# A new order of work in the last stage's tiles and at the end of the stage before

**Profiler page.** One profiled execution on the slowest core, in us unless ns is written; L12 is line 12 of the kernel. 1 busy time (PEld: TensorE's weight loads), 2 busy tenths in 40 slices (PEclk: granted clock), 3 DMA queues, 4 the chain that ended last, 5 costly groups with the idle time before them and its releaser, 6 DMA issues. The chain is left out here.

```text
span 1563.3 us, 27934 instructions
## 1 busy us (share of the span) xinstructions
PE 1385.0 (89%) x10097; PEld 1278.0 (82%) x10097; DVE 1042.4 (67%) x1880; ACT 879.8 (56%) x1526; POOL 271.2 (17%) x161
## 2 busy tenths in 40 slices
PE   5899979999999999997499999989979848788776
PEld 5899869999999999997488988978868737677665
DVE  5600138888888889887333556777978676787763
ACT  3423357687777776764333456757657655555423
POOL 2500014263353444242010010001000000000000
PEclk8999999999999999998699999999989978888888
DMA  7233221142142133215565487689968557434001
GB/s 230 81 121 121 107 76 55 54 135 107 54 134 92 69 115 127 107 54 162 109 182 134 135 228 216 176 249 255 259 193 233 214 188 267 151 123 166 21 1 54
DMA packets 76930, 217.00 MB, mean 139 GB/s; under 512 B 7040, under 2 KB 13504, under 8 KB 72768
## 3 DMA queue, kind: packets, MB, share of 16 engines
q1 hardware_dynamic: 70112, 176.28, 32.6%
q0 software_dynamic: 6752, 39.85, 11.8%
HBM read 131.69 MB, written 84.41 MB: 138 GB/s over the span
## 5 line engine op out<-in xcount | busy, mean ns | idle before, releaser
L67 PE MATMUL bank<-T_then_woT_then_measT_hi,fold_then_intT_hi 128*128 x768 | 220.7, 287 | 9.1 <-DVE fold_then_intT_lo L978 5.9
L68 PE MATMUL bank<-T_then_woT_then_measT_lo,fold_then_intT_hi 128*128 x768 | 217.8, 284 | 0.0
L69 PE MATMUL bank<-T_then_woT_then_measT_hi,fold_then_intT_lo 128*128 x768 | 217.8, 284 | 0.0
L67 PE MATMUL bank<-fold_then_intT_hi,attn_hi 128*128 128x512 f32 x384 | 153.5, 400 | 11.8 <-issue 10.1
L67 PE MATMUL bank<-q_then_out_parts,T_then_woT_then_measT_hi 128*128 128x256 f32 x512 | 150.0, 293 | 11.6 <-DMA q_then_out_parts<-attended 8.7
L67 PEld LDWEIGHTS bank<-T_then_woT_then_measT_hi,fold_then_intT_hi 128*128 128x128 f32 x768 | 147.8, 192 | 13.2 <-issue 6.6
L68 PE MATMUL bank<-fold_then_intT_lo,attn_hi 128*128 128x512 f32 x384 | 152.2, 396 | 0.0
L69 PE MATMUL bank<-fold_then_intT_hi,attn_lo 128*128 128x512 f32 x384 | 151.8, 395 | 0.0
L68 PEld LDWEIGHTS bank<-T_then_woT_then_measT_lo,fold_then_intT_hi 128*128 128x128 f32 x768 | 148.0, 193 | 0.0
L69 PEld LDWEIGHTS bank<-T_then_woT_then_measT_hi,fold_then_intT_lo 128*128 128x128 f32 x768 | 147.9, 193 | 0.0
L69 PE MATMUL bank<-q_then_out_parts,T_then_woT_then_measT_lo 128*128 128x256 f32 x512 | 146.2, 286 | 0.0
(11 more groups left out here) (255 smaller groups left out, 3752.7 us busy)
## 6 DMA issues: line engine op xcount, KB each, us to landing
attended<-oT_split SPq DMA_DIRECT2D x17, 2048.0 KB, 7.2
q_then_out_parts<-attended POOLq DMA_DIRECT2D x64, 512.0 KB, 9.4
carry<-states SPq DMA_DIRECT2D x34, 768.0 KB, 7.4
states<-z_out SPq DMA_DIRECT2D x32, 768.0 KB, 4.1
folded_weights<-fold_out SPq DMA_DIRECT2D x32, 384.0 KB, 2.3
carry<-folded_weights SPq DMA_DIRECT2D x32, 384.0 KB, 4.5
cosines_of_pairs<-cosines SPq DMA_DIRECT2D x34, 256.0 KB, 2.7
carry<-cosines_of_pairs SPq DMA_DIRECT2D x34, 256.0 KB, 3.8
```

The source lines that it names most:

```text
L67: nc.tensor.matmul(out, lh, rh, start=first, stop=False)
L68: nc.tensor.matmul(out, lh, rl, start=False, stop=False)
L69: return nc.tensor.matmul(out, ll, rh, start=False, stop=last)
```

**Timings so far.**

| | before |
|---|---|
| time, median of 3 runs | 1562.29 us (1561.72 to 1563.03) |
| profiled execution, its time | 1565.15 us |
| its span | 1563.3 us, 27934 instructions |
| mean granted TensorE clock | 0.942 |
| PE busy | 1385.0 us (89%) |
| DVE busy | 1042.4 us (67%) |
| ACT busy | 879.8 us (56%) |
| POOL busy | 271.2 us (17%) |

**Reference program.**

```python
attn_r = out_r @ Wo_r.T + bo_r
attn_i = out_i @ Wo_i.T + bo_i
R = einsum('bnd,ned->bne', attn_r, int_Wr) - einsum('bnd,ned->bne', attn_i, int_Wi)
I = einsum('bnd,ned->bne', attn_r, int_Wi) + einsum('bnd,ned->bne', attn_i, int_Wr)
Ri, Ii = R[:, :, None, :], I[:, :, None, :]
Rj, Ij = R[:, None, :, :], I[:, None, :, :]
phase = arctan2(Ii * Rj - Ri * Ij, Ri * Rj + Ii * Ij)
f = cos(phase) * strength[..., None]
sup_r = einsum('bijd,bjd->bd', f, R)
sup_i = einsum('bijd,bjd->bd', f, I)
norm = sqrt(sum(sup_r ** 2 + sup_i ** 2, axis=-1, keepdims=True) + 1e-8)
mr = (sup_r @ meas_Mr.T - sup_i @ meas_Mi.T) / norm
mi = (sup_r @ meas_Mi.T + sup_i @ meas_Mr.T) / norm
amp = sqrt(mr ** 2 + mi ** 2)
out = gelu(layernorm(amp @ post_W.T + post_b) * post_g + post_be)
```

**Change tried.** In stage_measure, measure and superpose are split by real and imaginary part, and TensorE's order per tile becomes superpose, turn of the amplitudes, first half of measure, last layer, second half. ScalarE's and VectorE's loops are rearranged accordingly: cosines and gains are made one tile ahead instead of two, the norm and the amplitude's root of tile t - 1 come at the head of tile t's turn, the negation is taken from the high part in SBUF, and the last layer's weights are turned in two halves around superpose(0). The wait for the post vectors moves behind the weights of tile 1. In stage_interact the order of the three products is (0, 1, 2), the wait for the turned weights is taken part by part, the measurement rows and the first tile's states, magnitudes and cosines are loaded earlier or in halves, and the work of the last step is interleaved anew on ScalarE and VectorE. The core of the diff:

```diff
-                if s == STEPS - 1:
+                if s == STEPS - 2:
                     sp.wait_ge(s_tf, turn_0(N))
                     for ri, src in enumerate((meas_r, meas_i)):
                         sp.dma_start(rows[:, ri], src.rearrange("(m p) d -> p m d", p=P)).then_inc(s_meas, 16)
-                if s == STEPS:
-                    first_tile_rest()
-                if s == STEPS:
-                    first_tile_cosines()
+                if s == STEPS - 1:
+                    first_tile_old()
                 if 2 <= s:
                     store_cosines(s - 2, 1)
-                if s == STEPS:
-                    post_rows()
+                if s == STEPS - 1:
+                    first_tile_mags()
                 if 1 <= s <= STEPS:
                     store_z(s - 1, 0)
                     load_others(s - 1, 1)
                 if s == STEPS - 1:
-                    first_tile_old()
+                    first_tile_cosines(0)
+                    first_tile_rest()
+                if s == STEPS:
+                    first_tile_cosines(1)
+                    post_rows()
...
-                pe.wait_ge(s_tlo, turn_0(n + 1))
...
+                        if q == 0 and t == 0:
+                            pe.wait_ge(s_tlo, turn_0(n) + max((nth + 1) * KD, n_t - 5 + nth))
...
+            s = STEPS
+            for nth in range(3):
+                attn_hi(s - 1, nth)
+            squares(s - 2, 1)
+            inverse_squares(s - 2, 0)
+            late_step(2)
+            meas_hi((4, 5))
+            k1(s - 1, 0)
+            logs(s - 2, 1)
+            root_inverses(s - 2, 1)
+            inverse_squares(s - 2, 1)
+            squares(s - 1, 0)
+            meas_hi((6, 7))
+            first_gains()
+            k1(s - 1, 1)
+            squares(s - 1, 1)
         @block.vector
...
             s = STEPS
             meas_lo((3,))
-            for nth in range(3):
-                attn_lo(s - 1, nth)
+            first_late_mag2()
+            attn_lo(s - 1, 0)
             state(s - 2, 1)
+            attn_lo(s - 1, 1)
             mag2(s - 2, 1)
+            attn_lo(s - 1, 2)
             meas_lo((4, 5))
             cosines(s - 2, 0)
             products(s - 2, 1, False)
-            first_late_mag2()
-            cosines(s - 2, 1)
             first_late_dots()
             first_late_cosine()
             state(s - 1, 0)
             meas_lo((6, 7))
-            first_gains()
             products(s - 1, 0, True)
+            cosines(s - 2, 1)
+            first_gains(range(4))
             state(s - 1, 1)
+            first_gains(range(4, 6))
             mag2(s - 1, 1)
+            first_gains(range(6, len(NEXT)))
...
+            load_mags(1)
             load_z(1)
-            load_mags(1)
             load_cosines(1)
             for i, v in enumerate(post_vectors):
                 sp.dma_start(vectors[:, i], v.partition_broadcast(P)).then_inc(s_vec, 16)
-            for t in range(1, TILES):
-                if t > 1:
-                    load_cosines(t)
-                if t + 1 < TILES:
-                    load_z(t + 1)
-                    load_mags(t + 1)
+            load_z(2)
+            load_mags(2)
+            for t in range(TILES - 1):
+                if t + 2 < TILES:
+                    load_cosines(t + 2)
+                if t + 3 < TILES:
+                    load_mags(t + 3)
+                    load_z(t + 3)
...
-            def measure(t):
-                pe.wait_ge(s_slo, RI * (t + 1))
-                at_least(pe, s_a2, RI * t)
-                for o, terms in enumerate((((0, 1), (1, 0)), ((0, 0), (2, 1)))):
-                    for i, (s, m) in enumerate(terms):
-                        if s == 2:
-                            pe.wait_ge(s_sneg, t + 1)
-                        for k in range(KD):
-                            mm = three(nc, banks[B_M + o][:], [v[:, s, k] for v in supT], [v[:, m, k] for v in mT],
-                                       i == 0 and k == 0, i == 1 and k == KD - 1)
-                            if i == 1 and k == KD - 1:
-                                mm.then_inc(s_mf, 1)
-                            if o == 0:
-                                norm_part(t, i * KD + k)
+            def measure(t, ri):
+                pe.wait_ge(s_slo, RI * t + ri + 1)
+                if ri == 0:
+                    at_least(pe, s_a2, RI * t)
+                for o, (s, m) in enumerate((((0, 1), (0, 0)), ((1, 0), (2, 1)))[ri]):
+                    if s == 2:
+                        pe.wait_ge(s_sneg, t + 1)
+                    for k in range(KD):
+                        mm = three(nc, banks[B_M + o][:], [v[:, s, k] for v in supT], [v[:, m, k] for v in mT],
+                                   ri == 0 and k == 0, ri == 1 and k == KD - 1)
+                        if ri == 1 and k == KD - 1:
+                            mm.then_inc(s_mf, 1)
+                        if o == 0:
+                            norm_part(t, ri * KD + k)
...
+            turn_post(0)
+            turn_post(1)
             pe.wait_ge(s_const, 3)
-            superpose(0)
-            pe.wait_ge(s_tlo, KD)
-            measure(0)
+            superpose(0, 0)
+            superpose(0, 1)
+            turn_post(2)
+            turn_post(3)
+            pe.wait_ge(s_tlo, 2)
+            measure(0, 0)
+            measure(0, 1)
             for t in range(1, TILES):
-                superpose(t)
+                superpose(t, 0)
+                superpose(t, 1)
+                if t == 1:
+                    pe.wait_ge(s_tlo, KD)
                 turn_amp(t - 1)
+                measure(t, 0)
                 last_layer(t - 1)
-                measure(t)
+                measure(t, 1)
             turn_amp(TILES - 1)
...
+            def supT_hi(t, ri):
+                if ri == 0:
+                    at_least(act, s_mf, RI * t)
+                    at_least(act, s_nf, t)
+                act.wait_ge(s_sf, RI * t + ri + 1)
+                bank = banks[B_SUP + ri][:]
+                nc.scalar.activation(supT[0][:, ri].rearrange("p k f -> p (k f)"), bank, ACT.Identity).then_inc(s_hi, 1)
+                nc.scalar.activation(squares[:, ri], bank, ACT.Square).then_inc(s_shi, 1)
             def negate(t):
+                act.wait_ge(s_hi, RI * (t + 1))
+                nc.scalar.activation(supT[0][:, 2].rearrange("p k f -> p (k f)"),
+                                     f32(supT[0][:, 1]).rearrange("p k f -> p (k f)"), ACT.Identity, scale=-1.0)
...
-            for m in range(KD):
-                post_hi(m)
-            for t in range(TILES):
-                supT_hi(t)
-                if t:
-                    ampT_hi(t - 1)
+            post_hi(0)
+            post_hi(1)
+            inverses(1)
+            for ri in range(RI):
+                supT_hi(0, ri)
+            post_hi(2)
+            post_hi(3)
+            negate(0)
+            gains(1)
+            inverses(2)
+            for o in range(RI):
+                amplitude_squares(0, o)
+            for t in range(1, TILES):
+                norm(t - 1)
+                amplitude(t - 1)
+                if t > 1:
+                    deviation(t - 2)
+                supT_hi(t, 0)
+                if t + 1 < TILES and not late_first(t + 1):
+                    gains(t + 1)
+                supT_hi(t, 1)
+                ampT_hi(t - 1)
                 negate(t)
-                if t == 0:
-                    inverses(1)
-                    gains(1)
-                if t + 2 < TILES:
+                if t + 1 < TILES and late_first(t + 1):
+                    gains(t + 1)
+                if t + 2 < TILES and NLATE[t + 2] < 2:
                     inverses(t + 2)
                 if t == TILES - 1:
                     for u in range(NEAR):
                         gelu(u)
-                amplitude_squares(t, 0)
-                norm(t)
-                if t:
-                    deviation(t - 1)
-                amplitude_squares(t, 1)
-                if t + 2 < TILES and not late_first(t + 2):
-                    gains(t + 2)
-                amplitude(t)
-                if t + 2 < TILES and late_first(t + 2):
-                    gains(t + 2)
-            ampT_hi(TILES - 1)
-            deviation(TILES - 1)
+                for o in range(RI):
+                    amplitude_squares(t, o)
+                if t + 2 < TILES and NLATE[t + 2] > 1:
+                    inverses(t + 2)
+            t = TILES
+            norm(t - 1)
+            amplitude(t - 1)
+            deviation(t - 2)
+            ampT_hi(t - 1)
+            deviation(t - 1)
...
+            def weight(t, ri):
+                if ri == 0:
+                    dve.wait_ge(s_g, len(NEXT) * (t + 1))
+                    dve.wait_ge(s_zin[t % 2], z_count(t))
+                    if t == 0:
+                        dve.wait_ge(shared.s_zrest, 16)
+                at_least(dve, s_sf, RI * (t - 1) + ri + 1)
...
-            weight(0)
```

(180 more changed lines are left out.)

47 lines of the change are left out of this document (20 added, 27 removed).

**Outcome.** The kernel now needs 2.5% less time.

The changed kernel takes 1523.76 us, median of four runs (1516.48 to 1526.73), against 1562.01 us before: a ratio of 0.9746, 95% interval 0.9726 to 0.9766. The profiled execution took 1526.73 us, with a span of 1524.9 us. The gain of 38 us lies where the change acts, in the last stage and at the seam ahead of it.

What follows compares the result with a forecast made beforehand. The prediction took the order of VectorE's queue to bound the last stage, with neither engine saturated. Its terms, 18 + 8 + 5.7 + 4 = 35.7 us gained, led to a forecast of 1527 us, range 1508 to 1549.

Steps and rivals of the forecast that it cites:

- Some 18 us from the waits for ampT_lo: Last stage's tiles: starting TensorE on half of measure, with gains behind ampT_lo, takes back some 18 of 41.8 us.
- VectorE's fill as the floor of about 30 us in the heavy tiles: Last stage's heavy tiles: VectorE, busy 43.39 of 50 us, keeps the 34.7 us period from falling below about 30 us.
- The inverses in ScalarE's queue: Tiles with two or three late pairs: inverses delay amplitude and supT_hi by 6 to 8 us; 1570 us, slower at 0.07.
- 8 us at the stage's start: Last stage's start: no 7.6 us VectorE wait for post vectors ahead of supT_lo, superpose(0) before two post turns; 8 us.
- 5.7 us for the measurement rows: End of the interactions: loading the measurement rows a step earlier removes TensorE's wait of 5.7 us.
- 4 us at the join: Seam ahead of the last stage: finer waits and spread gains return perhaps 4 us of TensorE's 19.6 us wait.

**Why the prediction was right, and where its reasons were not.**

**The cause.** The kernel became faster by 38 us, and some 31 us of that lie in the last stage. In its tiles 2 to 6 TensorE waited 17.1 us instead of 32.8 at the same busy time of 128 us, which is the 15.9 us that these tiles gained. Two orders do it together: TensorE does half of measure ahead of the last layer, and VectorE adds up the gains behind ampT_lo instead of ahead of supT_lo. With TensorE's order alone put back the kernel took 1552.4 us, with the gains alone put back 1554.4 us, with both 1575.3 us, slower than the 1562.5 us of before.

| tiles 2 to 6 | length, us | TensorE waits | TensorE busy | granted clock | VectorE busy |
|---|---|---|---|---|---|
| before | 161.1 | 32.8 | 128.3 | 0.87 | 119.3 |
| after | 145.2 | 17.1 | 128.1 | 0.93 | 124.6 |
| after, TensorE's order back | 164.2 | 34.6 | 129.6 | 0.86 | 124.3 |
| after, gains back | 168.1 | 39.8 | 128.3 | 0.86 | 123.5 |
| after, both back | 186.5 | 56.3 | 130.1 | 0.82 | 123.5 |
| after, inverses moved ahead | 132.0 | 9.3 | 122.7 | 0.96 | 123.9 |

In each row length is busy time plus waits, and but for the last row the busy times differ by 2 us at most: the lengths differ by the waits. The Trainium skill, "PSUM — Partial Sum Buffer", section "Engine vs sequencer instructions", says that the queues of ScalarE and VectorE are strictly first in, first out. The traces agree: with the gains put back ahead of supT_lo, they began at 1373.93 us in tile 3 and supT_lo, with no wait of its own, only at 1379.25.

Here ampT_lo is the low part of the turned amplitudes, which the last layer needs, and supT_lo the low part of the turned sums, which measure needs; VectorE makes both.

**Some 18 us from the waits for ampT_lo** (one wait a tile, 41.8 us in all): right in size, 15.9 us in tiles 2 to 6 and 2.2 us behind them. The mechanism, TensorE's start on half of measure and the gains behind ampT_lo, was right too. One of the eight waits, 5.1 us, stands ahead of tile 2 and is counted below, at the stage's start; with it this term would be up to 23 us. What the forecast did not see is that this is a balance. Against the kernel with both orders put back, the orders are worth 186.5 - 145.2 = 41.3 us in these tiles; what else was rearranged costs 186.5 - 161.1 = 25.4 us. The second figure holds for the gains as they were put back, one tile ahead; before they were made two tiles ahead.

**VectorE's fill as the floor of about 30 us in the heavy tiles** (said of the turns in which two or three late pairs are made): wrong as a floor of them all, and this is the step that failed. It came from a stretch of 50 us in tiles 5 and 6 in which VectorE was busy 43.39 us. When the root inverses of the late pairs were moved ahead of the squares on ScalarE, and nothing taken from VectorE, tiles 3 and 4 fell from 29.7 and 29.9 to 23.6 and 26.3 us, and the kernel to 1511.2 us. In the changed kernel VectorE had been busy 25.5 and 24.5 us of these two tiles; the inverses held them. Only then did fill decide: VectorE was busy 23.4 us in tile 3, where TensorE never stood still, 26.1 in tile 4 and 28.5 in tile 5. Tiles 5 and 6 stayed at 29.5 and 29.3 us, so for tile 5 the 30 us were nearly right. The floor is each tile's own work, and one stretch does not give it for the others.

**The inverses in ScalarE's queue** (named as the way to slower, with 6 to 8 us of delay a tile): the delay is there, 6.2 us in tile 3, and it is what held tiles 3 and 4 at 30 us; only its price was lower than the gain. Moving the inverses away brought 12.6 us. What makes up the rest of the 25.4 us is open: the inverses were not moved in a kernel without the two orders.

**8 us at the stage's start**, from the wait for the post vectors and from superpose(0) ahead of two of the turns of the last layer's weights: 12.9 us were measured up to superpose(2). The wait for the post vectors, 7.6 us long before, cost 3.4 us in the run that put it back, which the intervals do not separate from no change: without it VectorE waits 4.8 us at the same place for ScalarE. The traces show TensorE's waits in this stretch falling from 5.1 + 4.9 + 4.3 to 4.3 us; the 5.1 us are the first of the eight waits for ampT_lo, and without them the start gained 7.8 us. No run takes the new order of tiles 0 and 1 apart, so its share is argued from these waits and not shown.

**5.7 us for the measurement rows and 4 us at the join, at the end of the interactions**: 9.7 us were forecast. With the interactions of before alone put back the kernel took 1530.7 us, 6.9 more. The wait for the rows is gone, but some 3 us had been gained ahead of it: at the starts of the states, where the turned weights are now awaited part by part, TensorE no longer stands 10.1 us, though it waits 6.8 us more for the projected attention output. How the 6.9 us divide is not shown. The wait at the join, from which the 4 us were to come, stayed at 20 us: the gains of tile 0 now wait on ScalarE 7.7 us for the last stored cosines to be loaded, and VectorE waits 7.1 us for ScalarE there.

By the two traces the terms are off by 0.1 us in the tiles, by 4.9 at the start and by -2.4 ahead of it. They partly cancel, so that the total came this close (38.3 us against 35.7) is in part luck.

**What to carry to other kernels.**

Where TensorE waits once a tile for one operand, look at all the in-order queues on the way to it: here one engine's new order brought nothing in the tiles without the other's, and the order in a third queue, ScalarE's, kept back another 12.6 us. Before a busy share is called a floor, read it tile by tile (here 23.4, 26.1 and 28.5 us in three tiles that follow one another), and ask whether the engine's queue or another's holds the tile up. A wait behind which another would have stood is worth the difference of the two at most, not its length: here a wait of 9.7 us stood in place of one of 4.8 us, and cost 3.4 us.

**What the runs showed of the hardware.**

The granted clock of TensorE followed its waits: 0.82 in the five tiles with 56.3 us of waits, 0.87 with 32.8, 0.93 with 17.1 and 0.96 with 9.3. In tile 3 of the changed kernel, after waits of 1.79 and 1.22 us with 0.66 us of work between them, a matmul of 512 columns in measure started every 0.43 us; with the inverses moved ahead, and no such wait, every 0.23 us. The granted clock was 0.50 in the first stretch (1371.2 to 1377.3 us) and 1.00 in the second (1366.2 to 1372.0 us), the engine's levels of 1.2 and 2.4 GHz:

```profile
1371.21 0.80 PE L67 MATMUL bank<-T_then_woT_then_measT_hi,supT_hi 128*128 128x512 f32 x1 [1.22 <-DVE supT_lo L2051]
1371.80 0.63 PE L68 MATMUL bank<-T_then_woT_then_measT_lo,supT_hi 128*128 128x512 f32 x1
1372.23 0.63 PE L69 MATMUL bank<-T_then_woT_then_measT_hi,supT_lo 128*128 128x512 f32 x1
```

```profile
1366.52 0.39 PE L68 MATMUL bank<-T_then_woT_then_measT_lo,supT_hi 128*128 128x512 f32 x1
1366.75 0.39 PE L69 MATMUL bank<-T_then_woT_then_measT_hi,supT_lo 128*128 128x512 f32 x1
```

Yet the busy time of the five tiles moved only with the largest change of the clock, from 128 to 122.7 us, and not from before to after.

Three table loads of ScalarE, 1.28 us each, are 3.8 us of the way from the squares to the root. The Trainium skill, "ScalarE: Activation LUTs", section "What ACT_TABLE_LOAD costs", gives about 1283 ns for the load itself; the trace agrees with 1.28 us.
